# Second step of a graph network: the first addends of R g are loaded into another pair of staging places

## The diff under test

The loads of the addends for tiles 0 and 1 are issued in the loop that stores the first parts, at i = 4, before the panels and before the store of tile 4's part. They go to places 2 and 3, and so do all later addends of this stage; `rg2_step` reads and writes there, and the sums are stored from there. The wait for all stores from places 0 and 1, which `load_part` had, stands in `load_part2`, the next that loads into them.

```diff
-            for i in range(NT):
+            def load_part(i):
+                if i >= 2:
+                    sp.wait_ge(part2_stored[i % 2], 16 * uses(i - 2))
+                sp.wait_ge(part_stored[i % 2], 16 * uses(i))
+                sp.dma_start(stg(2 + i % 2, i), part_d[span(i), :]).then_inc(part_loaded[i % 2], 16)
+
+            for i in range(NT):
+                if i == 4:
+                    load_part(0)
+                    load_part(1)
                 if i == NT - 3:
                     load_panel(0, xa_u_made, NT)
...
-            def load_part(i):
-                if i >= 2:
-                    sp.wait_ge(part2_stored[i % 2], 16 * uses(i - 2))
-                sp.wait_ge(part_stored[i % 2], 16 * uses(i))
-                if i < 2:
-
-                    sp.wait_ge(part_stored[i % 2], 16 * total(i % 2))
-                sp.dma_start(stg(i % 2, i), part_d[span(i), :]).then_inc(part_loaded[i % 2], 16)
-
-            load_part(0)
-            load_part(1)
             for i in range(NT):
                 if 3 <= i + 2 < NT:
                     load_panel(i + 2, rg_made, i + 1)
                 sp.wait_ge(part2_made, i + 1)
-                sp.dma_start(part2_d[span(i), :], stg(i % 2, i)).then_inc(part2_stored[i % 2], 16)
+                sp.dma_start(part2_d[span(i), :], stg(2 + i % 2, i)).then_inc(part2_stored[i % 2], 16)
                 if i + 2 < NT:
                     load_part(i + 2)
 
 
             def load_part2(i):
                 if i < 2:
+                    sp.wait_ge(part_stored[i % 2], 16 * total(i % 2))
                     sp.wait_ge(part2_stored[i % 2], 16 * total(i % 2))
...
-                nc.vector.scalar_tensor_tensor(out=stg(i % 2, i), in0=ACC[(i + 1) % 2][0:R, :], scalar=rR[0:R, i:i + 1],
-                                               in1=stg(i % 2, i), op0=ALU.mult, op1=ALU.add).then_inc(part2_made, 1)
+                nc.vector.scalar_tensor_tensor(out=stg(2 + i % 2, i), in0=ACC[(i + 1) % 2][0:R, :], scalar=rR[0:R, i:i + 1],
+                                               in1=stg(2 + i % 2, i), op0=ALU.mult, op1=ALU.add).then_inc(part2_made, 1)
```

## What the kernel has to compute

```python
# x: 1354 x 512, adj: 1354 x 1354 (sparse, float32)
h = relu(layernorm(x))
S = adj + eye;  R = S / S.sum(axis=1)
Z = 0;  Xf = Xa = h
for s in range(2):
    logits = (Xa @ W1) @ W2 @ (Xa @ W3).T
    A = softmax of the largest logits of each row that hold 0.9 of its probability
    Xf = R @ Xf;  Xa = A @ Xa
    Z = Z + Xf @ U1[s] + Xa @ U2[s]
x = x + layernorm(h + Z) * gamma + beta
h = relu(layernorm(x))
x = x + 1e-8 * ones @ normalised((adj + adj.T) / 2) @ h   # the last layer
```

## The kernel as it stood

| what | value |
|---|---|
| median of 3 runs | 936.86 us |
| the profiled execution, its time | 936.05 us |
| its span in the profile | 934.3 us |
| granted clock of TensorE, mean | 0.943 |
| TensorE busy (PE) | 808.7 us, 87% |
| VectorE busy (DVE) | 632.5 us, 68% |
| ScalarE busy (ACT) | 347.2 us, 37% |
| chain that ended last: PE, DVE, ACT, DMA | 46%, 33%, 8%, 5% |

### Profiler output for the unedited kernel

The page is one execution under the profiler, slowest core; times in us unless marked ns, Lnnn a source line. Parts: engine busy times, 40 slices in busy tenths (PEclk is TensorE's granted clock), DMA queues, the critical chain, the costliest instruction groups (busy, mean ns, idle before and its releaser), DMA issues.

```text
span 934.3 us, 10274 instructions
## 1 busy us (share of the span) xinstructions
PE 808.7 (87%) x3647; PEld 645.3 (69%) x3647; DVE 632.5 (68%) x1270; ACT 347.2 (37%) x516; POOL 120.1 (13%) x156
## 2 busy tenths in 40 slices
PE   2756899999888888978988799887898789999997
PEld 1644778887667767856766577666676667877885
DVE  7466999974748777328877666989889777860000
ACT  4654323323121211235786665024555543330000
POOL 2400100000000000000000000002565620002350
PEclk9985899999999998989999899898988999999999
DMA  8911556463420110347444667310113457836772
GB/s 289 307 51 46 213 199 250 170 240 119 153 74 30 46 46 24 104 133 260 160 172 171 209 234 249 126 53 23 47 58 116 153 163 246 298 113 240 261 262 100
DMA packets 72998, 145.00 MB, mean 155 GB/s; under 512 B 6458, under 2 KB 42526, under 8 KB 67680
## 3 DMA queue, kind: packets, MB, share of 16 engines
q1 hardware_dynamic: 72928, 144.18, 44.7%
HBM read 98.04 MB, written 46.13 MB: 154 GB/s over the span
## 4 chain that ended last, share of the span: by engine, by line
PE 46%; DVE 33%; ACT 8%; DMA 5%; issue 5%; DVEq 1%; SPq 0%; POOL 0%; ACTq 0%; POOLq 0%
PE ACC L1997 29%; PE ACC L2015 7%; DVE cand L1569 5%; DVE X L1579 5%; ACT X L1096 5%; DMA part_d<-STG 3%; DVE X L1597 3%; DVE E L1649 2%; PE ACC L1915 2%; PE BIG L1969 2%; PE BIG L1932 2%; PE BIG L1981 2%; DVE PAN L1373 2%; DVE state L1356 1%; DMA STG<-part_d 1%
## 5 line engine op out<-in xcount | busy, mean ns | idle before, releaser
L1997 PE MATMUL ACC<-XA,PAN 128*128 128x512 f32 (+3 forms) x1452 | 352.4, 402 | 17.7 <-DVE STG L1433 5.8
L1997 PEld LDWEIGHTS ACC<-XA,PAN 128*128 128x128 f32 (+3 forms) x1452 | 271.7, 189 | 84.9 <-issue 14.6
L1444 DVE SCALAR_TENSOR_TENSOR X<-E,state 128x1354 bf16<-128x1354 f32 (+1 forms) x69 | 109.4, 1632 | 0.1
L1096 ACT ACTIVATE X<-E,state 128x1354 bf16<-128x1354 f32 (+1 forms) x60 | 84.7, 1415 | 20.1 <-DVE state L1540 20.1
L1997 PE MATMUL ACC<-XB,PAN 128*128 128x512 f32 (+3 forms) x363 | 82.7, 390 | 0.0
L1997 PEld LDWEIGHTS ACC<-XB,PAN 128*128 128x128 f32 (+3 forms) x363 | 66.7, 184 | 15.8
L1010 ACT CAST PAN<-BIG 128x1408 fp32r<-128x1408 f32 x33 | 43.9, 1330 | 70.7 <-PE BIG L1981 70.7
L2202 PE MATMUL ACC<-XB,PAN 128*128 128x512 f32 (+3 forms) x242 | 68.2, 446 | 0.0
L798 POOL TENSOR_TENSOR STG<-STG,AR 128x512 f32<-128x512 f32 x8 | 10.8, 1344 | 413.8 <-DMA STG<-in_x_dram 411.5
L2202 PEld LDWEIGHTS ACC<-XB,PAN 128*128 128x128 f32 (+3 forms) x242 | 52.4, 217 | 13.6
L1024 ACT ACTIVATE STG<-ACC,state 128x512 f32<-128x512 f32 (+1 forms) x22 | 15.1, 688 | 112.4 <-PE ACC L1997 60.3
(11 more groups left out here) (265 smaller groups left out, 1111.8 us busy)
## 6 DMA issues: line engine op xcount, KB each, us to landing
PAN<-panels_d SPq DMA_DIRECT2D x22, 1408.0 KB, 6.3
panels_d<-PAN SPq DMA_DIRECT2D x11, 1408.0 KB, 5.6
E<-panels_d SPq DMA_DIRECT2D x8, 1408.0 KB
AR<-in_adj_dram SPq DMA_DIRECT2D x10, 677.0 KB, 5.9
E<-in_adj_dram SPq DMA_DIRECT2D x10, 640.0 KB
ht_d<-XB SPq DMA_DIRECT2D x22, 256.0 KB, 3.7
XB<-ht_d SPq DMA_DIRECT2D x11, 512.0 KB, 4.5
xat_d<-XB SPq DMA_DIRECT2D x11, 512.0 KB, 3.5
```

Source lines behind the costliest of these rows:

```text
L1096: last = nc.scalar.activation(X[0:R, N + 8:2 * N + 8].bitcast(BF16)[:, o:o + N], Et(i), f, bias=minus_try[0:R, i:i + 1], accum_out=out_[0: ...
L1444: nc.vector.scalar_tensor_tensor(out=scratch(len(evaluated))[0:R, :], in0=Et(i), scalar=t_try[0:R, i:i + 1], in1=Et(i), op0=ALU.is_gt, op1 ...
L1997: last = nc.tensor.matmul(acc[0:R, :], pan(slot, ph)[0:c, k * P:k * P + R], nat(rhs, rh, k), start=(m == 0), stop=(m == n - 1))
```

## A guess before measuring

VectorE and TensorE take turns around the change, and later panels queue behind stores. A lead of 7.2 us less about 1 us to the panels leaves some 6 us: 930.8 us, range 928.3 to 934.5.

## Timing with the edit

New time over old: 0.9953, so close to no change.

The changed kernel takes 932.71 us, the median of 15 runs (926.79 to 935.71), against 935.99 us (932.27 to 941.52, 15 runs) for the kernel before. The ratio is 0.9953, with a 95% interval of 0.9936 to 0.9971: a gain of 4.4 us (2.7 to 6.0). The two medians lie 3.3 us apart and the means of the runs 4.4 us. The profiled execution took 929.88 us, which is 2.8 us under its own median, so the two profiles lie further apart (6.2 us) than the medians.

What follows compares the result with a forecast made beforehand.

Steps and rivals of the forecast that it cites:

- The first addends are loaded at about 470: Start of the second step's search: addends of tiles 0 and 1 in the other two places, first addition at 519.3.
- Product 2 starts at 523.3: TensorE, once panel 2 lands: starts 4.6 us earlier than 527.9, and keeping full clock without the gap saves another 2.5 us.
- VectorE is 7.2 us ahead at its third addition: VectorE reaches its third addition at about 530.7 and finds the product ready at about 531.1, 7.2 us ahead.
- Panel 3 goes out at 525 to 526 and panel 4 at 532.5: Panel issues, 5 to 6 us ahead: panel 3 instead of at 530.65, panel 4 instead of at 538.3.
- About 1 us is lost to the panels and some 6 us are left: The sum: 7.2 us ahead at the third addition, less about 1 us to the panels, some 6 us.
- From 578.5 on VectorE hands its lead to the end: VectorE sets the pace from 578.5 up to 712, and what it is ahead then it hands to the end.
- The way to a slower end: Later panels: TensorE's clock falls to 0.73 in two products, 2 x 2.6 us, after 2 us gained: 940 us; slower 0.03.

## Afterwards

### Why the prediction was right, and which of its steps missed

The forecast was 930.8 us, some 6 us less. Measured were 932.71 us against 935.99 us, a ratio of 0.9953 (0.9936 to 0.9971), which is 4.4 us less. The main cause is the one forecast: the first addend of R g is in its place before VectorE asks for it. In the kernel before, its load landed behind a panel of 1.4 MB, gamma and beta, and VectorE stood 7.72 us, then TensorE 5.81 us, and the store of the first sum and panel 3 behind it went out late. Undoing the early issue and keeping the new places gave 1.0005 (0.9982 to 1.0028): the whole gain was gone.

- *The first addends are loaded at about 470, and the first addition comes at 519.3 instead of 527.04.* Right: the loads were issued at 466.64, and the addition came at 519.68, with no wait.
- *Product 2 starts at 523.3, when its panel has landed, and keeps full clock, worth 4.6 us and 2.5 us.* It kept full clock (7.7 us at 1.00 against 10.3 us at 0.73), but started at about 525.7. This is the step that failed, and the term is the landing of panel 2. The forecast gave it the 7.2 us that panel 1 had taken. Panel 2 itself had taken 9.0 us in the profile before, right behind the 74-row store and with gamma and beta behind it, and took 9.1 us after the change: it was there at 525.5, so product 2 could not have started earlier. Product 1 was late too, and ended at 525.6: it had waited 6.53 us for its panel, began at 516.00 instead of 514.34 and ran 9.6 us at 0.80. The forecast had taken its 7.8 us at full clock from the old profile. The full clock was the luck of that profile and not something the change took away: in two kernels that issue what the kernel before issues up to that point (one with the new places alone, one with another accumulator for product 2), product 1 waited 5.79 and 5.86 us and took 9.85 us (granted clock 0.77) and 10.53 us (0.72). Panel 1 itself took 8.4 to 9.4 us to land in the three kernels with the early issue and whole 74-row transfers, and 7.1 to 7.6 us in the six with the late issue; why is not shown. Which of the two ends held product 2 this one profile cannot tell, as they lie 0.1 us apart. With panel 1 loaded earlier product 1 ended first, and product 2 waited 0.50 us for panel 2.
- *VectorE is 7.2 us ahead at its third addition.* Mis-sized with product 2: 4.4 us (538.33 to 533.94).
- *Panel 3 goes out at 525 to 526 and panel 4 at 532.5.* They went out at 527.97 and 535.31. The store of the first sum took 7.1 us to land behind panel 2.
- *About 1 us is lost to the panels and some 6 us are left.* In the profiles the additions of the last tiles are 5.5 us ahead (tile 7: 578.50 to 572.99), which agrees by a different path and in part by luck: 4.4 us at the third, and more later, as the products of the kernel before had fallen further behind (tile 4: 554.93 to 549.64). The profiled execution after is 2.8 us under its median, so this agreement is better than the timed runs support. They give 4.4 us, 1.6 us under the forecast.
- *From 578.5 on VectorE hands its lead to the end.* Nearly: of the 5.5 us, 4.7 us are left where TensorE starts the next layer's product (754.76 to 750.08).
- *The way to a slower end, TensorE running into later panels at a low clock.* It did not happen: from 534.30 to 564.6 it ran four products with 1.00 granted.

Why were the new places needed at all? In the old ones the addend must wait until the last first part, 74 rows, is stored. That store took 5.2 us with nothing else under way, at a busy share of 9.0% of the 16 DMA engines, with two packets of less than 512 B; issued as 64 and 10 rows it took 2.5 us, with 26 such packets. The Trainium skill (DMA: Bandwidth & Descriptors, "Why a DMA increments its semaphore by 16 and not by 1") says that a transfer from this queue uses the largest number of engines, up to 16, that divides the slowest dimension of both its sides, and that each of them posts one completion. For 74 rows that is 2, for 64 and 10 rows 16 and 10. The traces agree, with their 2 and 26 small packets. With the old places kept and only the order of the loads changed, panel 2 went out 6.2 us behind that store instead of 0.35 us and the ratio was 1.0017 (0.9988 to 1.0046); with the new places, the same order and no earlier issue it was 0.9969 (0.9945 to 0.9993), and the early issue with the new places gave the 0.9953.

Was it TensorE's gap and not the addend? With the gap closed by another accumulator and the addend late as before, product 2 ran 7.66 us at once behind product 1, TensorE then waited 3.64 us for panel 3, and the ratio was 0.9988 (0.9964 to 1.0011). So the gap is not the main cause by itself: what it was worth came back as a wait for the panel behind the late store. The interval does not exclude a part of the gain.

The 74-row load and store also hold back the panels that are issued right behind them. With both split in the changed kernel, panel 1 landed after 6.1 us instead of 8.7 and panel 2 after 6.1 us instead of 9.1. In the profiles of all the other kernels here panel 1 took 7.1 us or more. Product 2 started 2.3 us earlier against the last part's store, and the kernel took 929.61 us, ratio 0.9909 (0.9881 to 0.9936). That is 8.5 us under the kernel before, against 4.4 us for the change alone, measured in another series. How much of it arises in this stage stays open: in the one profile taken of it, product 3 waited 2.65 us for its panel, ran at a low clock and gave the lead back.

### What to carry to other kernels

When a small load shares a queue with large ones, ask for its place in that queue, not only for what releases it: removing its wait brought nothing as long as the load stood behind a panel of 1.4 MB (ratio 1.0005). A load of known data belongs far ahead, in a buffer that is idle by then, so that neither its landing nor its issue is near the large transfers. And before taking a time from the old trace, take it from the transfer that is meant: panel 2 had taken 9.0 us in the old trace itself, and its neighbour's 7.2 us made the forecast 2.2 us too early at the start of product 2, most of the 2.4 us by which it missed. A start that follows a wait for a panel, as that of product 1, moves from one profile to the next as well.

### What the hardware showed that was not expected

- A store of 74 partitions of 2 KB (148 KB) took 5.2 us alone, at 28 GB/s, and a load of 128 partitions (256 KB) 2.6 us. Cut in 64 and 10 rows the store of the 74 took 2.5 us. A load of 256 KB issued while the 74-row store was under way landed after 6.1 us.
- The granted clock of TensorE was low after each idle time of 5.5 to 6.5 us: the next product ran at 0.73 before, 0.80 after, and 0.71 with the old places and the store split, 9.6 to 10.7 us instead of 7.7. It did so in the kernel with the old places and early order as well, behind an idle time of 3.57 us; five of its stretches of 1 us:

```profile
515.00:516.00 1.00, 1.00 (x4) 0.84 (x5) 1.00 (x4) 1.00 (x3) 0.00 (x0) 1.00 0.00 0
516.00:517.00 1.00, 1.00 (x4) 0.80 (x3) 1.00 (x2) 1.00 (x1) 0.00 (x0) 0.52 0.05 14
...
518.00:519.00 1.00, 1.00 (x4) 0.71 (x4) 1.00 (x3) 1.00 (x3) 0.00 (x0) 0.50 0.13 33
519.00:520.00 1.00, 1.00 (x5) 0.82 (x4) 0.65 (x2) 1.00 (x3) 0.00 (x0) 0.77 0.13 49
520.00:521.00 1.00, 1.00 (x6) 0.82 (x5) 0.00 (x0) 1.00 (x2) 0.00 (x0) 1.00 0.06 23
```

A granted clock of 0.50 is the lower of the two levels, 1.2 GHz, and 1.00 the upper, 2.4 GHz: the clock fell only when TensorE had been busy again since 514.98, and was back between 519 and 520, while TensorE was busy all along. The Trainium skill (TensorE: Matmul & The Clock Gate, "What's actually happening") puts it so: "the default state is throttled, and activity releases the throttle". The trace agrees with the release (0.50 at 518, 1.00 at 520). The fall came after the idle time here. In the changed kernel it came inside it: of the 6.53 us ahead of product 1 the last 3 us, from 513 on, show 0.50 to 0.53.
- The length of the idle time alone does not say what follows. In the kernel before, 2.95 us ahead of product 1 cost nothing: it ran 7.79 us at 1.00. In the changed kernel with the 74-row transfers split, 2.65 us ahead of product 3 were followed by 9.5 us at 0.82, with 0.50 granted from 534 to 536.
